# Packed set-up arrays, one product for the expert biases, bf16 bias rows and a new order in a three-sublayer decoder kernel

### What is the reference?

```python
# B=16 sequences of L=256 tokens, D=256, float32; x <- three sublayers, each with residual and layer norm
x = _layernorm(x + attn(x, ...))          # A
x = _layernorm(x + xattn(x, ctx, ...))    # B
x = _layernorm(x + ffn(x, ...))           # C

def attn(x, ...):
    z = causal depthwise conv of 4 taps over (x @ in_proj_w) + conv_b
    x_val, gate, s = z[..., :D], silu(z[..., D:2*D]), z[..., -K:]          # K = 32 heads
    time_weight = exp of softplus(decay_slopes / anchor_slopes) times position
    p = exp(clip(score_scale * s, -20, 20)) * time_weight
    poly = w[0] + w[1]*x_val - w[2]*x_val**2,  w = softmax(deriv_logits)
    re, im = cumsum(p*poly*cos(x_val*theta)), cumsum(p*poly*sin(x_val*theta)), each / cumsum(p)
    y = (re * rs * norm_scale[:HM]) @ W_re + (im * rs * norm_scale[HM:]) @ W_im   # rs: rms over a head
    return (y * gate) @ out_proj_w

def xattn(query, key, value, ...):
    Q, K, V = query@Wq + bq, key@Wk + bk, value@Wv + bv        # 16 heads
    corr = irfft(rfft(Q) * conj(rfft(K))).mean(-1)             # along the sequence
    w, idx = top_k(corr, 5); w = softmax(w)
    return (sum_k w_k * roll(V, idx_k)) @ Wo + bo

def _fused_branch(Q, K, V, W, U, b, ...):                     # KEXP = 8 experts of R = 64
    prod = einsum('btd,kdr->btkr', Q, V) * cumsum(einsum('btd,kdr->btkr', K, W), axis=1)
    weights = softmax(gelu(Q @ router_w1.T + router_b1) @ router_w2.T + router_b2 + expert_bias)
    out = einsum('btkr,kdr->btd', prod * weights[..., None], U) + weights @ b     # expert biases
    return out / arange(1, L + 1)[None, :, None]
def ffn(x, ...):                       # Q = x@W_Q.T, K = x@W_K.T
    return (_fused_branch(Q, K, ...) + alpha_bi * _fused_branch(Q@W_inv.T, K@W_inv.T, ...)) @ W_O.T
```

### Which lines change?

Small arrays of A are packed on the host, unchanged in value, into the one array `consts`, repeated over partitions where needed, and the columns of in_proj are put in the kernel's order, so that the 33 loads of them become three: constants and in_proj from SyncE, with x between them, and the spread matrices from ScalarE's queue. The constants are derived with VectorE, ScalarE and GpSimd side by side, and the first transposes wait for x and `consts` alone. The router weights and biases are split into bf16 parts laid out over all 128 rows, so that one product covers all pairs of parts; three small copies on the chip bring the bias parts to their rows. The bias rows of B become three bf16 parts at rows 0, 32 and 64 in place of two F32R rows. The lists of steps of all engines are put in another order, of which a few lines are shown.

```diff
-C_ID, C_HS, C_HM, C_POS, C_RN, C_M0, C_E8, C_SG, C_LO, C_END = 0, 128, 192, 200, 456, 458, 460, 588, 590, 592
+WIDTHS = dict(ident=P, heads=2 * HEADS, headm=8, pos=L, rn=2, m0=2, sign=2, alpha=1, own=1, scores=6, slope=1, deriv=8,
+              taps=NZ * TAPS, conv_b=NZ, theta=2 * M, y=2 * M * HD, scale=2 * M)
+COLUMN = {}
+C_END = 0
+for _name, _width in WIDTHS.items():
+    COLUMN[_name] = slice(C_END, C_END + _width)
+    C_END += _width
...
-        psel = sb("psel", [P, SEQ, D], F32R)
-        pouter = sb("pouter", [P, SEQ, P], F32R)
+
+        def column(name):
+            return cst[:, COLUMN[name]]
+
+        ident = column("ident")
+        hsel = column("heads").rearrange("p (h k) -> p h k", h=2)
+        headm = column("headm")
+        pos, rn = column("pos"), column("rn")
+        m0, m1 = column("m0")[:, 0:1], column("m0")[:, 1:2]
+        sgn, off = column("sign")[0:NS, 0:1], column("sign")[0:NS, 1:2]
+        sw = column("scores")[0:NS, :]
+        slope = column("slope")[0:NS, :]
+        dl = column("deriv")
+        cw = column("taps").rearrange("p (j k) -> p j k", k=TAPS)
+        cb = column("conv_b")
+        thn = column("theta").rearrange("p (h m) -> p h m", m=M)
+        yraw = column("y").rearrange("p (a n) -> p a n", n=HD)
+        scale = column("scale")
+        spreads = sb("spreads", [P, SEQ, D + P], F32R)
+        psel, pouter = spreads[:, :, 0:D], spreads[:, :, D:D + P]
         sel = sb("sel", [P, NJ, P], BF16)
-        win = sb("win", [P, DT, NZ * P])
+        win = sb("win", [P, DT, NZ * P + HEADS])
+        wsr = win[:, :, NZ * P:NZ * P + HEADS]
...
-        bsel = sb("bsel", [P, 2, P], F32R)
-        brow = sb("brow", [P, 3, D], F32R)
+        bsel = sb("bsel", [P, 2, P], BF16)
+        brow = sb("brow", [P, 3, D], BF16)
...
+        spread_raw = acc[:, 0, :, :].rearrange("p a n -> p (a n)")[:, 0:SEQ * (D + P)].rearrange("p (b n) -> p b n", b=SEQ)
         bqk = cor[0:1, 0:2, :]
         borow, bvo = cor[0:1, 2, :], cor[0:1, 3, :]
+        bmid = cor[0:1, 3:5, :].rearrange("p a n -> p (a n)").bitcast(BF16)[:, 0:3 * D].rearrange("p (a n) -> p a n", a=3)
...
-        LOADS_S += [(cst[:, :], consts), (pselraw, expand)]
-        columns = in_proj.rearrange("(t p) n -> p t n", p=P)
-        LOADS_A += [(win[:, :, 0:H], columns[:, :, 0:H]), (win[:, :, H:P], columns[:, :, 3 * H:4 * H]),
-                    (win[:, :, P:2 * P], columns[:, :, H:3 * H]), (win[:, :, D:2 * D], columns[:, :, D:2 * D]),
-                    (wsr[:, :, :], in_proj[:, 2 * D:2 * D + HEADS].rearrange("(t p) n -> p t n", p=P))]
...
-            for dst, src in LOADS_S:
-                sp.dma_start(dst, src).then_inc(w_small, 16)
-            for dst, src in LOADS_A[:5]:
-                sp.dma_start(dst, src).then_inc(w_attn, 16)
+            sp.dma_start(cst[:, :], consts).then_inc(w_small, 16)
             sp.dma_start(xa[:, :, :], rows(x, 0)).then_inc(xa_in, 16)
-            for dst, src in LOADS_A[5:]:
-                sp.dma_start(dst, src).then_inc(w_attn, 16)
+            sp.dma_start(win[:, :, :], in_proj.rearrange("(t p) n -> p t n", p=P)).then_inc(w_attn, 16)
...
-            pe.wait_ge(w_small, 16 * len(LOADS_S))
-            pe.wait_ge(chain, SETUP_COL)
-            mm(ps[:, 2, 0:2 * M * HD], e8, y8s.rearrange("p c m n -> p (c m n)"), start=True, stop=True)\
-                .then_inc(pe_s, 1)
-            pe.wait_ge(ready, 1)
...
             def a_transpose(i, t):
                 if t == 0:
                     pe.wait_ge(xa_in, 16 * i + 16)
+                    if is_first(i):
+                        pe.wait_ge(w_small, 16)
                 o = free_a(i, "xT", t)
                 for q in range(NQ):
                     last = nc.tensor.transpose(o[:, q * P:(q + 1) * P], xa[:, q, t * P:(t + 1) * P], ident)
...
             def a_scores(i):
 
                 o = free_a(i, "zs")
                 pe.wait_ge(*ACT_A.at(i, "xT", 1))
+                if is_first(i):
+                    pe.wait_ge(w_attn, 16)
                 for b in range(SEQ):
...
                 o = free_c(i, "out", n)
                 pe.wait_ge(*VEC_C.at(i, "prod", NJ - 1))
                 if is_first(i):
-                    pe.wait_ge(parts, 2 * PARTS - 1)
+                    pe.wait_ge(placed, 16 * PARTS)
                 for q in range(2 * n, 2 * n + 2):
                     d = o[:, (q % 2) * D:(q % 2 + 1) * D]
                     for j in range(NJ):
                         mm(d, prod[:, j, q * P:(q + 1) * P], up[:, j, :], start=(j == 0), stop=False)
-                    for part in range(PARTS):
-                        last = mm(d, wparts[:, q * P:(q + 1) * P], bp3[:, part, :], start=False, stop=(part == PARTS - 1))
+                    last = mm(d, wparts[:, q * P:(q + 1) * P], bp3[:, 0, :], start=False, stop=True)
                 last.then_inc(*PE_C.tick("out", n))
...
             a_project(0, 2)
+            fold(0)
             a_project(0, 3)
-            fold(0)
             a_sums(0, 0)
...
+            act.dma_start(spread_raw, expand).then_inc(w_spread, 16)
             tables(EXP_LN)
             act.wait_ge(chain, 2)
             A(c32t[:, 9:10], c32t[:, 8:9], ACT.Exp).then_inc(act_s, 1)
-            act.wait_ge(chain, 3)
+            act.wait_ge(chain, 4)
+            A(dl[:, 4:7], dl[:, 0:3], ACT.Exp).then_inc(act_s, 1)
+            act.wait_ge(chain, 5)
             A(c32t[:, 11:12], c32t[:, 10:11], ACT.Ln).then_inc(act_s, 1)
-            act.wait_ge(chain, SETUP_DERIV)
-            A(dl[:, 4:7], dl[:, 0:3], ACT.Exp).then_inc(act_s, 1)
-            act.wait_ge(ready, 1)
+            act.wait_ge(w_spread, 16)
+            A(spreads[:, :, :], spread_raw, ACT.Copy).then_inc(act_s, 1)
...
-                    dst = w2t[:, :, 0:w] if kind == "w2" else bt[:, :, 0:PARTS * w].rearrange("p t (c n) -> p t c n", n=w)
+                    dst = w2t[:, :, 0:w] if kind == "w2" else bt.rearrange("p t (c n) -> p t c n", n=w)
                     src = o[:, 0:DT * w].rearrange("p (t n) -> p t n", t=DT)
                     if kind == "bt":
-                        src = src.unsqueeze(2).broadcast_to([P, DT, PARTS, w])
+                        src = src.unsqueeze(2).broadcast_to([P, DT, P // w, w])
...
-            for t in (rb2[:, :], w2t[:, :, :], bt, bp[:, :], wcols[:, :, :], bsel[:, :, :].bitcast(F32), brow[:, :, :].bitcast(F32)):
+            for t in (rb2[:, :], w2t[:, :, :], bt, bp[:, :], wcols[:, :, :], bsel[:, :, :], brow[:, :, :]):
                 G.memset(t, 0.0).then_inc(zeroed, 1)
+            G.memset(mask[:, :], 1.0).then_inc(zeroed, 1)
+            pool.wait_ge(zeroed, 8)
+            G.memset(mask[:, :].rearrange("p (s l) -> p s l", l=L)[:, :, 0:1], 0.0).then_inc(zeroed, 1)
+            pool.wait_ge(w_small, 16)
+            G.tensor_tensor(yraw, yraw, scale.unsqueeze(2).broadcast_to([P, 2 * M, HD]), ALU.mult).then_inc(zeroed, 1)
+            pool.wait_ge(zeroed, 10)
+            for c in range(2):
+                for m in range(M):
+                    G.tensor_tensor(wy[:, c, m, :].rearrange("p (k n) -> p k n", n=HD),
+                                    yraw[:, c * M + m, :].unsqueeze(1).broadcast_to([P, H // HD, HD]),
+                                    headm.unsqueeze(2).broadcast_to([P, H // HD, HD]), ALU.mult).then_inc(zeroed, 1)
...
+                pool.wait_ge(parts, 2 * PARTS - 1)
+                for low, high, n in ((32, 64, 1), (64, 96, 2), (112, 128, 1)):
+                    G.dma_start(bp3[low:high, 0, :], bp3[low:high, n, :]).then_inc(placed, 16)
...
+            link(TT(c32t[:, 12:13], c32t[:, 6:7], sgn, ALU.mult))
+            link(TT(c32t[:, 13:14], c32t[:, 6:7], off, ALU.mult))
+            link(TS(lt[:, :], pos[0:NS, :], c32t[:, 12:13], c32t[:, 13:14], ALU.mult, ALU.add))
+
+            link(TS(thn, thn, 1.0 / (2.0 * math.pi), None, ALU.mult))
...
-            dve.wait_ge(w_attn, 16 * len(LOADS_A))
-            link(TS(thn[:, :, :], thn[:, :, :], 1.0 / (2.0 * math.pi), None, ALU.mult))
-            link(V.memset(mask[:, :].rearrange("p (s l) -> p s l", l=L)[:, :, 0:1], 0.0))
-            link(V.tensor_copy(psel[:, :, :], pselraw))
-            outer = pselraw.rearrange("p b (q n) -> p b q n", n=H)[:, :, 0:4:3, :]
-            link(V.tensor_copy(pouter[:, :, :].rearrange("p b (q n) -> p b q n", n=H), outer))
-            link(V.tensor_copy(sw[:, :], c32[:, 0:6]))
-            link(TT(c32t[:, 12:13], c32t[:, 6:7], sgn, ALU.mult))
-            link(TT(c32t[:, 13:14], c32t[:, 6:7], off, ALU.mult))
-            link(TS(lt[:, :], pos[0:NS, :], c32t[:, 12:13], c32t[:, 13:14], ALU.mult, ALU.add))
-            dve.wait_ge(pe_s, 1)
-            link(V.tensor_copy(ybase, ps[:, 2, 0:2 * M * HD]))
-            for c in range(2):
-                for m in range(M):
-                    k = (c * M + m) * HD
-                    link(TT(wy[:, c, m, :].rearrange("p (k n) -> p k n", n=HD),
-                            ybase[:, k:k + HD].unsqueeze(1).broadcast_to([P, H // HD, HD]),
```

(209 more changed lines are left out.)

786 lines of the change are left out of this document (360 added, 426 removed).

### Where does the old version spend its time?

How to read it: one execution, slowest core, us unless ns; L and a number is a source line. 1 busy time by engine, 2 the same in 40 slices (tenths; PEclk the granted TensorE clock), 3 DMA queues, 4 the chain that set the end, 5 groups by cost and what they waited for, 6 DMA issues and landing times.

```text
span 985.7 us, 11073 instructions
## 1 busy us (share of the span) xinstructions
PE 880.5 (89%) x3738; PEld 532.0 (54%) x3738; DVE 759.7 (77%) x1285; ACT 543.3 (55%) x884; POOL 96.1 (10%) x160
## 2 busy tenths in 40 slices
PE   0559974999999999899999999999999998997896
PEld 0234642554675556564766465555665574656345
DVE  3667899699988998789988897899879895373231
ACT  0557658575757374766567573957375655311310
POOL 0002201100120003100210012000210023001000
PEclk9869995999999999999999999999999999999899
DMA  5906013310342006110611043101520060000000
GB/s 143 248 20 128 19 47 59 71 64 1 65 86 65 0 12 118 43 44 1 128 44 44 0 78 94 44 1 28 102 65 0 1 129 22 1 1 21 1 0 22
DMA packets 45994, 50.65 MB, mean 51 GB/s; under 512 B 19415, under 2 KB 39410, under 8 KB 45938
## 3 DMA queue, kind: packets, MB, share of 16 engines
q0 software_dynamic: 6912, 25.17, 13.5%
q1 hardware_dynamic: 39026, 24.77, 9.0%
HBM read 20.57 MB, written 4.19 MB: 25 GB/s over the span
## 4 chain that ended last, share of the span: by engine, by line
PE 69%; DVE 15%; ACT 10%; issue 3%; POOL 2%; SPq 2%; DMA 0%; ACTq 0%; DVEq 0%; POOLq 0%
PE ps L812 11%; PE ps L793 11%; PE ps L784 10%; PE ps L673 5%; PE ps L613 4%; PE ps L750 4%; PE ps L598 3%; PE ps L717 3%; PE ps L643 3%; PE ps L466 3%; PE ps L727 2%; DVE zc L2522 2%; DVE sc L2601 2%; ACT L1423 2%; PE ps L801 1%
## 5 line engine op out<-in xcount | busy, mean ns | idle before, releaser
L2601 DVE TENSOR_TENSOR_SCAN sc<-mask,sc 128x1024 f32<-128x1024 bf16 x64 | 146.2, 2284 | 0.5
L784 PE MATMUL ps<-cum,mw 128*128 128x512 f32 x256 | 122.1, 599 | 0.0
L793 PE MATMUL ps<-x2t,mv 128*128 128x512 f32 x256 | 121.4, 597 | 0.0
L812 PE MATMUL ps<-up,prod 128*128 128x256 f32 x512 | 116.4, 380 | 1.4 <-DVE prod L2835 0.9
L812 PEld LDWEIGHTS ps<-up,prod 128*128 128x128 f32 x512 | 94.8, 190 | 17.5 <-issue 5.6
L2341 POOL DMA_DIRECT2D acc<-sq x48 | 41.9, 874 | 587.4 <-ACT sq L1572 587.4
L1668 ACT ACTIVATE cs<-ps 128x512 f32<-128x512 f32 x64 | 38.0, 594 | 98.0 <-PE ps L784 98.0
L2593 DVE TENSOR_TENSOR sc<-sc,g 128x1024 f32<-128x1024 f32 x64 | 77.3, 1207 | 9.2 <-ACT sc L1556 9.2
L2522 DVE SCALAR_TENSOR_TENSOR zc<-ps,cw,zc 128x510 f32<-128x510 f32 (+2 forms) x96 | 71.2, 741 | 11.2 <-ACT zc L1485 8.9
L784 PEld LDWEIGHTS ps<-cum,mw 128*128 128x128 f32 x256 | 46.9, 190 | 59.8 <-issue 57.9
L598 PE MATMUL ps<-xt,win 128*128 128x512 f32 x128 | 66.3, 644 | 8.9 <-DVE zc L2522 8.9
(11 more groups left out here) (265 smaller groups left out, 1524.5 us busy)
## 6 DMA issues: line engine op xcount, KB each, us to landing
acc<-sq POOLq DMA_DIRECT2D x48, 512.0 KB, 4.6
xa<-in_x_dram SPq DMA_DIRECT2D x8, 512.0 KB, 4.3
xs_a<-in_x_dram SPq DMA_DIRECT2D x8, 512.0 KB, 3.6
cin<-in_ctx_dram SPq DMA_DIRECT2D x8, 512.0 KB, 4.5
out_dram<-prod SPq DMA_DIRECT2D x8, 512.0 KB, 2.9
prod<-in_L_ffn_V_fwd_dram SPq DMA_DIRECT2D x2, 256.0 KB
prod<-in_L_ffn_W_fwd_dram SPq DMA_DIRECT2D x2, 256.0 KB
prod<-in_L_ffn_W_inv_exp_dram SPq DMA_DIRECT2D x2, 256.0 KB
```

The lines of the kernel that those rows point to most:

```text
L784: last = mm(o, mw[:, t, br, c:c + P], cum[:, t, :], start=(t == 0), stop=(t == 1))
L793: last = mm(o, mv[:, t, br, c:c + P], x2t[:, t, :], start=(t == 0), stop=(t == 1))
L812: mm(d, prod[:, j, q * P:(q + 1) * P], up[:, j, :], start=(j == 0), stop=False)
L2601: V.tensor_tensor_scan(flat, mask[:, 0:2 * T], flat, 0.0, ALU.mult, ALU.add)\
```

### What were the times without the change?

| | |
|---|---|
| median of three runs | 986.42 us |
| profiled execution, its span | 987.52 us, 985.7 us |
| TensorE busy, VectorE, ScalarE, GpSimd | 880.5, 759.7, 543.3, 96.1 us |
| mean granted TensorE clock | 0.965 |
| TensorE products busy in 0 to 35 us | 9.90 us |
| in 35 to 60 us | 9.60 us of 25, granted clock 0.66 |
| in 60 to 150 us | 74.88 us of 90 |
| in 900 to 985.7 us | 65.90 us of 85.7 |
| load of x, 512 KB, issue to landing | 4.3 us |

### Faster or slower?

The edit saved 2.4% of the run time.

The kernel takes 964.33 us after the change (median of four runs, 963.35 to 964.80), against 987.31 us before on the same chip (median of four), 23.0 us less. The ratio taken over all executions is 0.9756, 95% interval 0.9728 to 0.9785. The profiled execution after took 964.8 us, its span is 963.0 us.

What follows compares the result with a forecast made beforehand. The prediction took set-up to bound the kernel at the start and TensorE from chunk 1 on. It summed 986.4 - 15 (set-up) - 7 (expert biases) - 1 (attention's bias) = 963 us, range 952 to 975 us.

Steps and rivals of the forecast that it cites:

- the set-up: At the start: three first loads, transposes not waiting for constants; first score product at 11 us, not 26.72; 15 us counted.
- the expert biases: Output stage: one product remains of three taking 0.33 us, so 0.22 us go 32 times, 7 us, all counted.
- TensorE is full from chunk 1 on: Between 150 and 900 us: TensorE's products busy 720 of 750 us, VectorE 629, so TensorE bounds the kernel there.
- the big loads move up as well: After the start: big loads come earlier too, so later folds should follow; part of the 15 us counted.
- The wider copies on VectorE: Wider copies of the split sit on VectorE, which was said to have slack; no cost in the sum.
- The attention's bias rows as bf16: Attention's bias product: adds only 0.12 us; as bf16, 64 of them give 1 us at most.
- The new order: Order of steps: counted as zero; with 30 us of TensorE idle in the middle, could give or take some 8 us.
- The rival: New order puts an unready product first in all eight chunks: 4 us stalls, 32 us, 995 us; slower given 0.03.

Runs made afterwards that it cites:

- the first four experiments: Kernel after with one part put back each: old set-up 980.64 us, three expert-bias products 971.33, F32R bias rows of B 964.56, old order 968.28.

### Why was the prediction right, with one term left open?

The main cause of the 23.0 us (987.31 to 964.33) is the set-up. With the old set-up alone put back the kernel took 980.64 us, so it is worth 16.3 us. The second cause is the expert biases: with three products in place of one the kernel took 971.33 us, 7.0 us more. The forecast was 963 us. That it came within 1.3 us of the measured time is in part luck: undone one at a time its terms are worth 27.4 us and not 23, and they don't simply add.

- The step that TensorE is full from chunk 1 on, so that what is saved at the start or taken from it counts in full. The outcome held, the reason only from C's first transposes (169 us) on. Between C's first transposes of chunk 0 and of chunk 7 TensorE was busy 705 of 727 us before and 701 of 721.5 us after. But between 120 and 150 us, with chunk 1 under way, it was busy 12.75 of 30 us after the change and VectorE 28.92. The lead of 16.0 us at the second chunk passed through that stretch and was still there at the end. A kernel with 30 unawaited loads ahead of x started its transposes 12.5 us late and its span was 12.4 us longer.
- The set-up: the first score product was put at 11 us in place of 26.72, for 15 us gained. The mechanism held and the size was a little small: it starts at 9.37 us, 17.35 us earlier, although x took 5.5 us to land and not the 4.3 us assumed. The first transposes start 17.3 us earlier; of this 16.0 us remain at the second chunk, and putting the old set-up back costs 16.3 us, 1.3 us over the term of the sum.
- What in the set-up cost the time: the issue of 33 loads, one after the other, by SyncE, and a wait of TensorE for constants that needed the last of them. Thirty loads of 2 KB put ahead of x in the new kernel took 14.2 us to issue and cost 11.7 us of kernel time, so issue alone can make a delay of this size. In the kernel before it worked by two paths: x was issued at 9.88 us in place of 1.20, and the transposes, which by an estimate could have started at 14.2 us for x, waited until 23.97 us for the constants, whose last load was issued at 17.11 us. How much of the 16.3 us goes with each is not shown by a run. The same wait put back in the new kernel, whose constants are ready at 10 us, delays the first transposes by only 3.3 us; that kernel took 968.06 us, 3.7 us more with overlapping intervals. The Trainium skill, page DMA: Bandwidth & Descriptors, section Rules for kernel authors, says to coalesce many small transfers into one large one, since under 64 KB one pays mostly overhead. This case agrees, with 14.2 us to issue 60 KB in 30 loads of 2 KB. The same page, section Issuing engines are not separate DMA queues, calls the sequencer's time to start a DMA usually small relative to the DMA itself. Here x, 512 KB, is issued in 0.44 us and there 5.5 us after its issue began, so that is so of a large load; with 30 small ones the issue, 0.47 us each, was what the next load waited for.
- That the big loads move up as well and the later steps follow. This held: between 35 and 60 us the DMA engines' share fell from 0.70 to 0.17, and after the load of x TensorE waits for no load in the first 100 us.
- The expert biases: two products of three go, 0.11 us each by the chain, 7 us. It was 7.0 us by the medians, and 5.2 us for 56 of the 64 products between the same two steps of the traces, 5.9 us for all by that measure. So the mechanism is shown and the size is right to about 1 us; the interval of the ratio is as wide as 6 us and can't say more. The wider copies on VectorE cost nothing that shows (604.1 us busy in the steady stretch against 601.7 us).
- The attention's bias rows as bf16: 1 us at most. With the F32R rows put back the kernel took 964.56 us, 0.2 us more and not to be told from none. That the product fell from 468 to 273 ns would have given 12.5 us for 64 of them; it did not, because it advances the next start by only 0.12 or 0.11 us. The Trainium skill, page TensorE: Matmul & The Clock Gate, section Back-to-back issue gap, says that the gap from one product to the next is what matters for sustained throughput, and puts it, for a product by itself at 2.4 GHz, at 2.5 ns more than the columns' own time, which gives an estimate of 109 ns for 256 columns. The trace agrees, with 0.11 us in bf16 where the granted clock is 1.00.
- The new order: zero, give or take 8 us. This is the step that stays open. With the old order put back the kernel took 968.28 us, 3.9 us more, but the intervals of the two ratios overlap (0.9728 to 0.9785 and 0.977 to 0.9836), and the profiled execution differs by 1.6 us only: the old order was 0.8 us ahead at C's first transposes and lost 2.3 us between those of chunk 0 and of chunk 7. On the old set-up the new order seems worth nothing: the kernel with the old set-up and all the rest is 6.2 us faster than before, and the two bias terms alone give 7.2 us. So zero was a fair centre, and perhaps 1 to 4 us too low. The rival, a stall of 4 us in each chunk and 995 us, did not come: the steady part became shorter and not longer.

The terms undone one at a time add to 16.3 + 7.0 + 0.2 + 3.9 = 27.4 us, more than the 23.0 us of the whole. The excess is of the size of the order's uncertain term; whether set-up and order overlap by a few us was not tried.

### What carries over to other kernels?

In a kernel whose steps hang on each other to the end, find the first thing that the bound engine waits for and what that was queued behind: here a start 12.5 us late ended 12.4 us late. Small loads are paid for by their issue ahead of whatever waits for a later load. Price a short product between others by the distance to the next start, not by its own duration or by the busy column: three small products into one gave 6 to 7 us, a change of type that shortened 64 products by 195 ns each gave nothing. And undo the parts one at a time before crediting a new order of steps, because most of what a bundle gains can lie in the other parts.

### What did the runs show that was not expected?

Executions of one kernel can differ by 5 us. The kernel in which the first transposes wait for the constants again took 965.67 and 965.80 us at mean granted clocks of 0.968 and 0.966, and 970.57 and 970.31 us at 0.956. One of the longer pair, 970.57 us, was the profiled one. Its busy time by stretch, and then that of the kernel after (stretch, length, then busy us and instructions of TensorE's products, its weight loads, VectorE, ScalarE and GpSimd, the granted clock, the DMA engines' share, GB/s):

```profile
150.00:200.00 50.00, 45.75 (x203) 25.80 (x204) 39.91 (x65) 29.18 (x45) 11.96 (x21) 0.87 0.38 86
200.00:880.00 680.00, 665.93 (x2836) 401.20 (x2852) 578.87 (x964) 402.39 (x647) 62.40 (x108) 0.99 0.20 46
```

```profile
150.00:200.00 50.00, 43.44 (x208) 24.65 (x204) 41.17 (x66) 35.12 (x54) 11.69 (x20) 1.00 0.36 86
200.00:880.00 680.00, 667.66 (x2852) 402.53 (x2852) 576.32 (x965) 398.09 (x641) 64.17 (x112) 0.99 0.20 45
```

After 200 us the two agree; between 150 and 200 us the granted clock is 0.87 in the one and 1.00 in the other (1.00 is the level of 2.4 GHz, and a mean below it holds time at 1.2 GHz). Between 120 and 150 us both had TensorE busy for 12.8 of 30 us. The start delayed by 3.3 us at the first transposes is 5.9 us late at C's first transposes (174.91 against 168.97 us) and 5.7 us at the end.

A loss of this kind need not last to the end. In the profiled execution of the kernel with F32R bias rows the granted clock between 150 and 200 us was 0.90, and C's first transposes began 3.2 us later than after the change, but its span of 963.4 us was only 0.4 us longer:

```profile
172.21 1.09 PE L717 MATMUL ps<-cst,x 128*128 128x128 f32 x8 [1.09 <-ACT x L1653]
```

Nor does the mean clock go with every difference: on the chip of the first four experiments the kernel before took 990.97 us in one execution and 986.80 us in another, both at 0.963. So the clock is a likely cause of the pairs and not a shown one, as only one execution of each kernel has a trace. A difference of 2 to 4 us between two orders of steps can be of this kind, and needs more than four executions to tell.
